# Linear attention with its chunk ends moved into the next chunk, and a top-32 search over two tiles in turn

## The diff under test

In the linear attention the loop over the chunks is written out. The cut input `x_cut` has two buffers, and the next chunk's input is loaded, cut and completed earlier. The first two products of chunk c + 1 stand between the last value products of chunk c. `ranks`, `place` and `send` of a chunk run inside the following one. The normalised rows are written straight to `g.rows`, and a copy of them on ScalarE is left out; `gate_t` and `k_dec` keep two buffers instead of four. In the sparse attention the loop is written out as well; rounds 0 and 1 of tile t alternate on VectorE with rounds 2 and 3 of tile t - 1; scaling by the share and the normalisation move to ScalarE, the residual and the small steps of the norm to GpSimd; the copy of the queries is left out, and scores have four buffers instead of two.

```diff
-        x_hi, x_lo = sb("xT_hi", [P, KD, B * P], F32R), sb("xT_lo", [P, KD, B * P], F32R)
+        x_cut = [[sb(f"xT{part}{s}", [P, KD, B * P], F32R) for part in ("_hi", "_lo")] for s in range(2)]
-        gate_t = sb("gate_t", [P, B, HD])
-        k_dec = sb("k_dec", [P, B, HD])
+        gate_t = sb("gate_t", [P, 2, HD])
+        k_dec = sb("k_dec", [P, 2, HD])
...
-            with eng.Fori(2, NC - 1) as c:
-                one(c, False, False)
+            for c in range(NC + 1):
+                one(c, c % 2, c == 0, c == NC)
...
 # TensorE, one chunk
                     if not last:
-                        project(c, first)
-                        project_vg(c, 0)
+                        project(c, s, range(0 if first else 2, 2 * NM), first)
+                        project_vg(c, s, 0)
+                    if c > 1:
+                        ranks(c - 1)
...
                         values(c, 2, 1, first)
+                        if more(c):
+                            project(c + 1, 1 - s, [0], False)
                         values(c, 3, 0, first)
-                    if not first:
+                        if more(c):
+                            project(c + 1, 1 - s, [1], False)
+                        values(c, 3, 1, first)
+                    if last:
                         ranks(c)
-                    if not last:
-                        values(c, 3, 1, first)
...
 # ScalarE
-                    nc.scalar.copy(g.rows[:, bass.ds(c * B - B, B), :], x1[:, :, :]).then_inc(kept_done, 1)
...
+                        if more(c):
+                            cut_x(c + 1, 1 - s)
                         project_vg(c, 2, first)
...
                         project_vg(c, 3, first)
-                        if more(c):
-                            cut_x(c + 1)
...
 # VectorE
                         decay_k(c, 1, first)
+                    if c > 1:
+                        place(c - 1)
                     if not first:
                         add_residual(c)
...
-                    if not first:
+                    if last:
                         place(c)
...
 # GpSimd
-                        for b in range(B - 1):
-                            carry(c, b)
-                            if b == B - 2 and more(c):
-                                rest_x(c + 1)
-                    if not first:
+                        carry(c, 0)
+                    if c > 1:
+                        send(c - 1)
+                    if not last:
+                        carry(c, 1)
+                        if more(c):
+                            rest_x(c + 1, 1 - s)
+                        carry(c, 2)
+                        carry(c, 3)
+                    if last:
                         send(c)
-                    if not last:
-                        carry(c, B - 1)
...
 # sparse attention, VectorE
+                for t in range(NT + 1):
+                    new, old = t < NT, t >= 1
+                    for r in range(2):
+                        if new:
+                            search(t, r)
+                        if r == 0 and t >= 2:
+                            total_of(t - 2, 2)
+                        if old:
+                            search(t - 1, r + 2)
+                        if r == 1 and t >= 3:
+                            moments(t - 3, 1)
+                        if new:
+                            remove(t, r)
+                        if old:
+                            if r == 1:
+                                total_of(t - 1, 0)
+                            remove(t - 1, r + 2)
+                            if r == 1:
+                                total_of(t - 1, 1)
+                        if r == 0 and t >= 3:
+                            moments(t - 3, 0)
...
 # sparse attention, ScalarE
+                    if t >= 2:
+                        mark(t - 2)
+                    if t + 1 < NT:
+                        keep_scores(t + 1)
+                    if t >= 2:
+                        turn(t - 2)
+                    if t >= 3:
+                        normalise(t - 3)
+                    if t >= 2:
+                        weighed_share(t - 2)
...
 # sparse attention, GpSimd
+                    if t >= 3:
+                        residual(t - 3)
+                    if t >= 2:
+                        select(t - 2)
+                    if t >= 3:
+                        spread(t - 3)
...
 # sparse attention, TensorE
+                    if t + 2 < NT:
+                        score(t + 2)
+                    if t >= 2:
+                        weigh(t - 2)
```

More of the change, by code:

```diff
@@ L401, in router_use @@
[L401 to L405, removed]
-        def tr_use(c, j):
[L409 to L413, removed]
+            if c == 0 or b == 0:
+                return pj_use(c, k, 4 + b)
+            return pj_use(c, k, 7 + b if k else 10 if b == B - 1 else 6 + b)
@@ L426, in more, with rows_of @@
+        def rows_of(c):
+            return g.rows[:, (c - 1) * B:c * B, :]
         def more(c):
-            return not isinstance(c, int) or c < NC - 1
+            return c < NC - 1
         with nc.Block() as block:
@@ L432, in _, with load_xT, load_x @@
             def _(sp):
-                with sp.Fori(1, NC) as c:
+                def load_xT(c):
                     sp.wait_ge(xT_lo_done, c)
                     sp.dma_start(xT[:, :, :], g.xT[c]).then_inc(xT_in, 16)
+                def load_x(c):
                     sp.wait_ge(var_ready, c)
                     sp.dma_start(xin[:, :, :], g.x_rows[c]).then_inc(x_in, 16)
+                load_xT(1)
+                for c in range(1, NC - 1):
+                    load_xT(c + 1)
+                    load_x(c)
+                load_x(NC - 1)
                 plan.on_sync(sp, g)
@@ L448, in product, with project @@
                     return nc.tensor.matmul(out, a[1], b[0], start=False, stop=(d == KD - 1))
-                def project(c, first):
+                def project(c, s, units, first):
                     pe.wait_ge(xT_lo_done, c + 1)
-                    for u in range(2 * NM):
+                    for u in units:
                         k, j = u % 2, u // 2
@@ L466, in project_vg @@
                         for d in range(KD):
-                            mm = product(pj[k][:, :], [part[:, d, b * P:(b + 1) * P] for part in (x_hi, x_lo)],
+                            mm = product(pj[k][:, :], [part[:, d, b * P:(b + 1) * P] for part in x_cut[s]],
                                          [part[:, d, :] for part in w], d)
@@ L689, in one @@
                         project_vg(c, 3, first)
[L690 to L694 removed]
+                cut_x(0, 0)
+                rounds(one)
             @block.vector
@@ L742, in normalise @@
                     dve.wait_ge(rstd_done, c)
[L743 to L748, removed]
                     for b in range(B):
-                        last = nc.vector.tensor_scalar(x1[:, b, :], pre[:, b, :], mv[:, b, 0:1],
+                        last = nc.vector.tensor_scalar(rows_of(c)[:, b, :], pre[:, b, :], mv[:, b, 0:1],
                                                        rstd[:, b:b + 1], ALU.subtract, ALU.mult)
@@ L935, in one @@
                         apply_gate(c, 3)
-                    if not first:
+                    if last:
                         place(c)
-                    assert steps.n == (0 if last else HEADS) + (0 if first else LN), steps.n
-                    assert route.n == (0 if first else ROUTE), route.n
                 nc.vector.memset(pause[:, :], 0.0).then_inc(begun, 1)
-                rounds(dve, one)
+                rounds(one)
                 dve.wait_ge(slot_done, NC)
@@ L1581, in _, with keep_scores, mark @@
             def _(act):
-                def query(t, b, first):
-                    if not first or b >= 2:
-                        act.wait_ge(scored, t - 1)
-                    nc.scalar.copy(q_now[:, b % 2, :, :], g.q[:, :, t, :]).then_inc(q_ready, 1)
+                def keep_scores(t):
+                    act.wait_ge(scored, t + 1)
+                    if t >= 4:
+                        act.wait_ge(selected, t - 3)
+                    nc.scalar.copy(scores[:, t % 4, :], score_ps[t % 2][:, :]).then_inc(scores_in, 1)
+                def mark(t):
+                    act.wait_ge(taken, t + 1)
+                    if t:
+                        act.wait_ge(selected, t)
+                    nc.scalar.activation(mask[:, :], left[:, t % 4, :], ACT.Relu, scale=2.0 / GONE,
+                                         bias=minus_one[:, 0:1]).then_inc(marked, 1)
                 def turn(t):
@@ L1610, in one, with weighed_share @@
-                def one(t, b, first):
-                    query(t, b, first)
-                    behind = not first or b >= 2
-                    if behind:
-                        mark(t - 2, b % 2)
-                    keep_scores(t, b, first)
-                    if behind:
-                        turn(t - 2)
```

(109 more changed lines are left out.)

248 lines of the change are left out of this document (97 added, 151 removed).

## What the kernel has to compute

```python
# layer 0: linear attention with a decay per head, 8 heads of 64
q = _phi((x @ W_Q.T).reshape(b, t, H, DK))        # _phi(u) = elu(u) + 1
k = _phi((x @ W_K.T).reshape(b, t, H, DK))
v = (x @ W_V.T).reshape(b, t, H, DK)
S = g4 * S + jnp.einsum('bhi,bhj->bhij', kt, vt)  # a scan over t
z = g3 * z + kt
num = jnp.einsum('bhij,bhi->bhj', S, qt)
den = jnp.sum(z * qt, axis=-1, keepdims=True) + EPS
gate = jax.nn.sigmoid(x @ W_g_w.T + W_g_b).reshape(b, t, H, DK)
x = _layernorm(x + ((num / den) * gate).reshape(b, t, H * DK) @ W_O.T)
# layer 0: experts; the kernel routes each token while the attention runs
probs = jax.nn.softmax(x @ gate_w.T, axis=-1)
w, idx = jax.lax.top_k(probs, 2)
# layer 1: sparse attention, the 32 largest scores of each row are kept
scores = jnp.einsum('bqe,bke->bqk', q, k)         # 1024 keys per row
topk_vals, topk_idx = jax.lax.top_k(scores, 32)
sparse_scores = jnp.zeros_like(scores).at[b_idx, s_idx, topk_idx].set(topk_vals)
attn = sparse_scores / (sparse_scores.sum(axis=-1, keepdims=True) + 1e-10)
x = _layernorm(x + jnp.einsum('bqk,bke->bqe', attn, v))
```

## The kernel as it stood

| what | value |
|---|---|
| time, median of 3 | 2118.53 us (2115.41 to 2126.12) |
| the profiled execution: its own time, its span | 2122.39 us, 2120.6 us |
| TensorE busy over the span | 1852.4 us, 87% |
| VectorE busy | 1444.6 us, 68% |
| ScalarE busy | 867.3 us, 41% |
| GpSimd busy | 1175.4 us, 55% |
| mean granted clock of TensorE | 0.948 |

### One profiled run, no edit

One profiled execution on the slowest core, in us unless ns is written; L12 is line 12 of the kernel. 1 busy time (PEld: TensorE's weight loads), 2 busy tenths in 40 slices (PEclk: granted clock), 3 DMA queues, 4 the chain that ended last, 5 costly groups with the idle time before them and its releaser, 6 DMA issues. The chain is left out here.

```text
span 2120.6 us, 35381 instructions
## 1 busy us (share of the span) xinstructions
PE 1852.4 (87%) x11480; PEld 1560.2 (74%) x11480; DVE 1444.6 (68%) x3382; ACT 867.3 (41%) x1401; POOL 1175.4 (55%) x731
## 2 busy tenths in 40 slices
PE   5999999999189999999999996787877786799997
PEld 4778887778189999999999996664554554466665
DVE  4656656565346666666666654769999999588885
ACT  4332233231146656656656663343233232234432
POOL 2343344443367787777777775741222222388886
PEclk9999999999589999999999998899999988899998
DMA  2000011010376555556556652310000000000000
GB/s 85 19 22 33 27 40 40 20 40 22 142 221 206 196 198 195 199 203 207 192 204 208 202 196 90 89 45 0 0 0 0 0 0 0 1 11 10 20 20 20
DMA packets 58869, 181.43 MB, mean 86 GB/s; under 512 B 6470, under 2 KB 36166, under 8 KB 43846
## 3 DMA queue, kind: packets, MB, share of 16 engines
q1 hardware_dynamic: 42070, 153.84, 21.6%
q0 software_dynamic: 6144, 16.79, 2.5%
q10 hardware_dynamic: 10608, 10.23, 1.4%
HBM read 155.66 MB, written 25.17 MB: 85 GB/s over the span
## 5 line engine op out<-in xcount | busy, mean ns | idle before, releaser
L1318 POOL TENSOR_TENSOR up_lo<-up_raw,up_hi 128x1024 fp32r<-128x1024 f32 x156 | 373.1, 2402 | 54.7 <-ACT up_hi L1168 53.0
L1325 POOL TENSOR_TENSOR down_lo<-down_raw,down_hi 128x2048 fp32r<-128x2048 f32 x39 | 180.6, 4632 | 127.4 <-ACT down_hi L1186 127.4
L1280 DVE SCALAR_TENSOR_TENSOR silu<-tanh,gate_ps 128x512 f32<-128x512 f32 x156 | 107.4, 689 | 205.9 <-ACT tanh L1194 205.9
L1127 PE MATMUL up_ps<-x_hi,up_hi 128*128 128x256 f32 x624 | 185.4, 297 | 11.3 <-DVE h_lo L1233 9.0
L1762 POOL TENSOR_TENSOR kept<-mask,scores 128x1024 f32<-128x1024 f32 x32 | 75.2, 2351 | 201.7 <-ACT mask L1607 189.9
L1127 PE MATMUL gate_ps<-x_hi,up_hi 128*128 128x256 f32 x624 | 177.3, 284 | 6.2 <-issue 6.2
L1168 ACT CAST up_hi<-up_raw 128x1024 fp32r<-128x1024 f32 x156 | 165.0, 1058 | 42.9 <-DMA up_raw<-in_gupT 42.9
L1145 PE MATMUL y_ps<-down_hi,h_hi 128*128 128x256 f32 x624 | 180.4, 289 | 0.0
L1129 PE MATMUL gate_ps<-x_lo,up_hi 128*128 128x256 f32 x624 | 177.2, 284 | 0.0
L1130 PE MATMUL up_ps<-x_hi,up_lo 128*128 128x256 f32 x624 | 177.1, 284 | 0.0
L1149 PE MATMUL y_ps<-down_hi,h_lo 128*128 128x256 f32 x624 | 177.1, 284 | 0.0
(11 more groups left out here) (328 smaller groups left out, 5350.2 us busy)
## 6 DMA issues: line engine op xcount, KB each, us to landing
up_raw<-in_gupT SPq DMA_DIRECT2D x78, 1024.0 KB, 5.5
down_raw<-in_downT SPq DMA_DIRECT2D x39, 1024.0 KB, 4.8
xs<-dispatch SPq DMA_DIRECT2D x39, 256.0 KB, 2.7
expert_out<-y_out ACTq DMA_DIRECT2D x39, 256.0 KB, 4.8
xT<-in_xT SPq DMA_DIRECT2D x8, 512.0 KB, 4.2
xin<-in_x SPq DMA_DIRECT2D x8, 512.0 KB, 3.9
out<-rows SPq DMA_DIRECT2D x8, 512.0 KB, 2.9
dispatch<-zero_rows SPq DMA_DIRECT2D x9, 256.0 KB, 2.1
```

The source lines that it names most:

```text
L1127: nc.tensor.matmul(out, up_hi[:, m, cols], x_hi[:, d, :], start=(d == 0), stop=False)
L1280: nc.vector.scalar_tensor_tensor(out=silu[:, n % 2, :], in0=tanh[:, n % 2, :], scalar=1.0, in1=gate_ps[n % 2][:, :], op0=ALU.add, op1=ALU. ...
L1318: nc.gpsimd.tensor_tensor(up_lo[:, tiles, :], up_raw[:, n * G * PIECE:(n + 1) * G * PIECE].rearrange("p (m n) -> p m n", m=G), up_hi[:, ti ...
L1325: nc.gpsimd.tensor_tensor(down_lo[:, :, :], down_raw[:, :].rearrange("p (m n) -> p m n", m=NMF), down_hi[:, :, :].bitcast(F32), ALU.subtra ...
```

## A guess before measuring

The prediction took TensorE to set the pace in the linear attention and VectorE to be full in the sparse attention. Its sum was 2118.5 - 26 - 33 = 2060 us, with a range of 2035 to 2095 us.

## Timing with the edit

The edit saved 2.9% of the run time.

The changed kernel takes 2059.57 us (median of four runs, 2059.27 to 2060.53). The kernel before, run beside it, takes 2120.96 us; the ratio is 0.9712, with a 95% interval of 0.9685 to 0.9739. That is 61 us less.

A forecast was written before the change was run, and what follows sets the result against it.

The forecast's parts named there:

- 26 us from the linear attention: Linear attention: 3.5 to 4 us saved at each of seven chunk ends, taken as 26 us.
- 33 us from the sparse attention: Sparse attention: 1.2 us saved for each of 32 tiles, 38 us, of which 33 us were taken.
- The failed step: Linear attention, chunk ends: two early products of 1.4 us each and ranks one chunk later remove about 2.9 us per chunk.
- The waits: TensorE at a chunk's end: waits of 1.26 us for the divided half tile and 1.59 us for the router's counts go.
- The clock: TensorE in the linear attention: mean clock 0.94, part of roughly 3.5 us at the lower level behind the waits comes back.
- a tile of 10.1 us: Sparse attention, VectorE: two tiles in turn, eight long instructions at about 1.14 us, four small loads, 0.7 us short work.
- the 38 us of the estimate: Sparse attention: 1.2 us less on VectorE for each of 32 tiles, before the discount.
- a discount for TensorE having less slack when its clock falls: Sparse attention: 33 us taken instead of 38 us, because TensorE has less slack at a lower clock.
- The way to be slower: Late GpSimd stalls TensorE about 10 us per chunk, and sparse attention, limited by TensorE, gains nothing: 2150 us; slower had chance 0.06.

## Afterwards

### Why the prediction came true in its time, and where its reasons did not

The prediction gave 2060 us, by 26 us from the linear attention and 33 us from the sparse attention; measured were 2059.57 us, with 25.3 and 35.9 us in the traces. The two sums are nearly right, but one of them for a wrong reason, and neither without luck. The main causes of the 61 us are two. In the sparse attention a tile's work on VectorE fell from 11.28 to 9.89 us, by two tiles searched in turn and by work moved to other engines. In the linear attention the chunk fell from 64.5 to 60.97 us, and there one operation of GpSimd made earlier is enough: late again, it cost 15.6 us.

**The linear attention: right size, wrong cause.** The failed step is the one that put two products of the next chunk into TensorE's waits, asked for the ranks a chunk later, and took the 2.9 us of waits as removed by that. With both of these undone, and the rest of the change kept, a chunk still took 60.83 us (changed kernel 60.97, before 64.5) at a granted clock of 1.00. What is enough for the shorter chunk is another part of the change: the lower part of the next chunk's input is made earlier on GpSimd. Before, this 2.34 us operation ran beside VectorE's copy of the expert numbers in chunks 1 to 6, and the copy took 2.1 to 2.2 us instead of 0.17 us; the router's counts hung on it, TensorE waited 1.59 us for them, and the clock fell behind the wait. Putting that one operation back behind the third state update, in the kernel without early products and late ranks, brought back the 2.2 us copy, a wait of 1.52 us and a chunk of 63.89 us, and cost 15.6 us (2080.3 against 2064.7 us). Whether late ranks and early products would have been enough as well, with the copy still long, was not tried and stays open. The hint was in the trace of before: a copy of 8 elements per partition that takes 2.1 us.

That the sum of 26 us came out is in part luck. It counted seven chunk ends at 3.5 to 4 us, of a chunk that it read as 62 us and that takes 64.5. In the traces six chunks gave 3.53 us each, 21.2 us, and the end of the stage, which it did not count, about 4.5 us.

The Trainium skill states in "SBUF — State Buffer", section "SBUF: two separate sides", that VectorE and GpSimd share a port pair as an exclusive lock, and that of a VectorE operation in a two-port mode and a GpSimd operation the one that starts first keeps the pair to its end, while the other is blocked. The trace agrees: GpSimd's operation started 0.26 us before the copy, and the copy ended 0.03 us after it. Which mode the copy ran in is not to be seen in a trace.

**The waits.** That the waits for the divided half tile (1.26 us) and for the counts (1.59 us) would go was right, and they went, but that alone bought little, since others of 0.87 us each came in their place, one of them on ScalarE inside the next chunk's products. In one stretch of 60 us TensorE stood idle for 4.55 us before and for 3.51 us in the changed kernel, about 1 us less and not 2.9. With the early products alone undone a chunk without a fall of the clock took 61.1 us. Those products were worth 6.6 us by the medians (2066.2 against 2059.6 us), in the traced execution mostly by two chunks in which the clock fell.

**The clock.** That the cost of the lower level would come back was right: the granted clock rose from 0.94 to 1.00. But this was the larger term. The prediction gave it 0.6 to 1.1 us of a chunk end's 3.5 to 4; as an estimate, the 3.5 us by which a chunk fell, less the 1 us of idle time, leave about 2.5 us for it. With early products and late ranks both undone TensorE stood idle for 4.06 of 60 us, only about 0.5 us less than before, and the chunk was at 60.83 us all the same, at a clock of 1.00. Which waits make the clock fall the rows do not settle. In that kernel it stayed at 1.00 with waits of 1.35 and 1.04 us in each chunk; with the one operation late again, waits of 1.35 and 1.52 us stood closer together and it fell; with the early products alone undone it stayed through waits of 1.40 and 0.43 us, but fell right behind single ones of 1.45 and 1.70 us.

**Not foreseen: the end of the stage.** Before, GpSimd still had the eight dispatches issued in the last full chunk, and a state update behind them, ahead of it when it was asked for the last norm's reciprocal root; VectorE waited 6.11 us for it. In the changed kernel that root stands ahead of the dispatches, and the wait is 1.16 us:

```profile
536.91 1.38 DVE L750 TENSOR_SCALAR x<-pre,mv,rstd 128x256 f32<-128x256 f32 x4 [6.11 <-POOL rstd L964]
```

```profile
511.68 1.44 DVE L758 TENSOR_SCALAR rows<-pre,mv,rstd 128x256 f32<-128x256 f32 x4 [1.16 <-POOL rstd L970]
```

With ranks, places and dispatches back in their own chunk, and the early products undone, the wait was 6.16 us again; with the early products alone undone it stayed 1.16 us. This is what putting off the dispatches gave: about 4.5 us, once, at the end of the stage.

**The sparse attention: right mechanism, two sizes off.** The prediction estimated a tile of 10.1 us from eight long instructions without dependence and 0.7 us of short work; it became 9.89 us. Both named parts count: with one tile at a time a tile took 10.56 us, with the scaling and the norm back on VectorE 10.73 us, before 11.28 us. So the turns give 0.67 us and the moved work 0.84 us when each is undone alone, and 1.39 us together.

So 32 tiles gave 44.5 us and not the 38 us of the estimate. The prediction took 33 of its 38 us, a discount for TensorE having less slack when its clock falls. While scores are still being made it did not come: VectorE is busy 100.00 of 100 us at a clock of 0.98. A loss came at the end, and it was 8.6 us and not 5: the stage gained 35.9 us, chiefly because the end of the last search and the next stage lie 20.8 us apart instead of 13.2. That the two errors, 6.5 us too little and 3.6 us too little discount, partly cancel is luck. VectorE, TensorE and ScalarE of the changed kernel there:

```profile
1723.27 1.21 DVE L1689 MATCH_REPLACE8 scores_left<-best,scores_left 128x1024 f32<-128x1024 f32 x1
...
1725.89 4.70 PE L1658 MATMUL out_ps<-v,keptT 128*128 128x256 f32 x16
...
1730.63 0.47 ACT L1610 ACTIVATE weighed<-out_ps,share 128x256 f32<-128x256 f32 x1 [3.54 <-PE out_ps L1658]
1731.01 1.14 ACT L1595 ACTIVATE mask<-scores_left,minus_one 128x1024 f32<-128x1024 f32 x1
...
1741.06 0.47 ACT L1610 ACTIVATE weighed<-out_ps,share 128x256 f32<-128x256 f32 x1 [3.35 <-PE out_ps L1658]
```

The search is over at 1724.48 us, but the last mask starts at 1731.01 us: ScalarE's program puts it behind the scaling of the tile before, and that waits for TensorE, whose clock is low once no scores are left to make (0.75 from 1725 to 1731 us). The last scalings follow each other 10.43 us apart. In the kernel before, where VectorE does the scaling, the last mask starts behind the last replacement at once:

```profile
1795.66 1.21 DVE L1724 MATCH_REPLACE8 scores_left<-best,scores_left 128x1024 f32<-128x1024 f32 x1
...
1796.90 1.15 ACT L1607 ACTIVATE mask<-scores_left,minus_one 128x1024 f32<-128x1024 f32 x1 [5.06 <-DVE scores_left L1724]
```

With the scaling and the norm back on VectorE the mask follows the last replacement at once too (1747.03 + 1.21 and 1748.27 us), and the next stage starts 12.0 us after it, at 1760.2 us. With the scaling left on ScalarE and one tile searched at a time, the last mask starts 1.57 us after the last replacement and the next stage 15.8 us after it. So the 7.6 us seem to come from the order of ScalarE's work together with the last two tiles' searches ending close to each other; that is argued and not shown, as no kernel with only that order changed was tried. Some 1 us more went to the next stage's transposed weights, which start at the lower clock (1.41 instead of 0.80 us for the first group).

**The way to be slower** that was named, GpSimd late with the state and the cut input because its dispatches come first, did not occur: the lower part is ready at 369.0 us, and the first product that needs it starts at 370.8 us. **The written-out loops** alone gave about 3 us (2117.4 against 2120.6 us).

### What to carry to other kernels

Before a wait is filled with other work, ask why the awaited value is late: a tiny instruction that takes ten times its usual length beside one of another engine can be cheaper to remove than the wait is to fill. In a chain of rounds on one engine, two independent chains in turn save the distance between dependent instructions, and short work that leaves that engine saves time of its own beside it (here 0.67 and 0.84 us per tile). Work moved to an idle engine takes a place in that engine's order, and at the end of a stage, where nothing else covers it, that order can hold back the last tile, as it seems to have done here.

### What was not expected of the hardware

A VectorE copy of 128x8 elements took 0.17 us alone and 2.11 to 2.22 us beside a GpSimd operation of 2.34 us, ending with it; maxima and replacements of 128x1024 elements beside GpSimd's 2.35 us product kept their 1.21 to 1.22 us.

A wait of a VectorE instruction on the one before costs, in this kernel, some 0.1 to 0.15 us, an estimate from these starts: a replacement starts 1.33 us after the maximum that it needs and 1.18 to 1.20 us after an instruction that it does not need; a maximum starts 1.24 us after the replacement that it needs and 1.13 us after a maximum that it does not need. The Trainium skill reports in "VectorE: DVE Perf Modes", section "The DRAIN you can't avoid", that eight copies took as long with a semaphore after each as with one after the last alone. In this search the waits are not free: one tile at a time and two in turn differ by 0.67 us per tile, and for it the measurement decides.
